# Eight-sequence gated transformer: the second group of the causal layers is normed during the first group's attention, gate biases are added later, the sequence experts run as one chain, and the loops over groups are written out

### What does this kernel compute?

```python
def _token_moe(h, gw, gb, w1, b1, w2, b2):          # a choice of 2 of 8 experts for each token
    cw = _combine_weights(h @ gw + gb)
    ...
def _seq_moe(h, gw, gb, w1, b1, w2, b2):            # one choice of 2 of 8 experts for a sequence
    cw = _combine_weights(h.mean(axis=1) @ gw + gb)
    out = jnp.zeros_like(h)
    for e in range(E):
        out = out + _ffn(h, w1[e], b1[e], w2[e], b2[e]) * cw[:, e, None, None]
    return out
for l in range(L):                                  # L = 2, D = 256, 16 heads of 16, DFF = 1024
    x = x + _attn(_ln(x, ln1_w[l], ln1_b[l]), wq[l], ...)      # causal, 112 x 112
    h = _ln(x, ln2_w[l], ln2_b[l])
    moe = _token_moe if l % 2 == 0 else _seq_moe
    x = x + moe(h, gate_w[l], gate_b[l], e_w1[l], e_b1[l], e_w2[l], e_b2[l])
```

### Which lines change?

Four things are done. In f0 and f1 the second group's first norm (in f1 also its gathered tokens' addition) is made while the first group is in attention, into another buffer (y), so that its turn can follow the first group's gate product; the first group's gate weights are computed during the second's attention. The gate bias of both groups (add_gate_bias) moves behind the second group's gate product: the first group's at once, the second's behind the routing products (f0) or the first expert pair (f1). The 16 sequence-expert pairs become one chain with the addition to x and the next layer's first norm inside it, and loads wait for earlier points. All loops over the two groups are written out on every engine, so their instructions stand in the program twice; the loop over token chunks stays.

```diff
             chunk_expert(0, 0)
             sp.wait_ge(s_scat, 16 * PAIRS)
             for r in range(1, TOK_SLOTS):
+                if r == 2:
+                    sp.wait_ge(*end["f0"])
                 chunk_expert(0, r)
...
                     if n == 2:
-                        sp.wait_ge(*end["f1"])
+                        sp.wait_ge(*p_f[1]["g_out"].at(ITERS - 1, 0, LANES - 1))
+                        sp.wait_ge(*p_f[1]["h_spread"].at(ITERS - 1, 0, LANES - 1))
                     if n >= SEQ_SLOTS:
                         sp.wait_ge(*p_m[1]["e_out"].at(0, n - SEQ_SLOTS))
                     if 2 <= n < SEQ_SLOTS:
                         sp.wait_ge(s_qw[n - 1], 48)
                     seq_expert(it, r)
-            sp.wait_ge(*end["m1"])
-            for it in range(ITERS):
-                for j in range(LANES):
-                    context("l3", it, j, p_l3x["v_out"].at(0, a3.tiles - 1, j) if it else None)
+            for j in range(LANES):
+                context("l3", 0, j, p_m[1]["gu_out"].at(0, 2 * (SEQ_ITEMS + TOP2 * (j + 1)) - 1))
+            for j in range(LANES):
+                context("l3", 1, j, p_l3x["v_out"].at(0, a3.tiles - 1, j))
...
             chain(p_l2x, 0, a2, name="l2x")
             x_rstds(g, use["f0"] + 1, 1)
             p = p_f[0]
-            with g.Fori(0, ITERS) as it:
-                norm_rstd(g, p, it, 0)
+            norm_rstd(g, p, 0, NORM_A)
+            norm_rstd(g, p, 0, NORM_B)
+            for it in range(ITERS):
                 attend_gpsimd(g, af[0], p, it)
-                norm_rstd(g, p, it, 1)
-                for j in range(LANES):
-                    g.wait_ge(*p["normed"].at(it, 2, j))
-                    g.tensor_copy(hrow[j][:, it, :], xn[j]).then_inc(p["h_kept"].sem, 1)
+                norm_rstd(g, p, 0, NORM_A2 + it)
 
             g.wait_ge(s_zero, 32)
             g.wait_ge(s_route, 8)
-            g.wait_ge(*p["h_kept"].at(ITERS - 1, 0, LANES - 1))
+            g.wait_ge(*p["normed"].at(0, f_norms(0)[NORM_B2], LANES - 1))
             for b in range(B):
...
-            for i in range(ITERS):
+            def gather(i):
                 for j in range(LANES):
                     for k in range(TOP2):
                         n = (i * LANES + j) * TOP2 + k
                         g.indirect_dma_start(tok_got[:, i, j, k, :], None, tok_outs,
                                              bass.IndirectOffsetOnAxis(ap=tok_slot[:, n:n + 1], axis=0))\
                             .then_inc(s_yg, 16)
-                if i + 1 < ITERS:
-                    g.wait_ge(s_yg, 16 * SEQ_ITEMS * (i + 1))
-            chain(p_f[1], 1, af[1], 1)
+
+            def gather_rest():
+                g.wait_ge(s_yg, 16 * SEQ_ITEMS)
+                gather(1)
+
+            p = p_f[1]
+            gather(0)
+            norm_rstd(g, p, 0, NORM_A)
+            attend_gpsimd(g, af[1], p, 0, {0: gather_rest, 1: lambda: norm_rstd(g, p, 0, NORM_B)})
+            norm_rstd(g, p, 0, NORM_A2)
+            attend_gpsimd(g, af[1], p, 1)
+            norm_rstd(g, p, 0, NORM_B2)
 
             g.wait_ge(s_wmean, 2)
-            g.wait_ge(*end["f1"])
+            g.wait_ge(*p_f[1]["g_out"].at(ITERS - 1, 0, LANES - 1))
...
+            def gate_exp(p, it):
+                act.wait_ge(*p["g_diff"].at(it))
+                act.activation(tiny[:, 1, :], tiny[:, 0, :], ACT.Exp).then_inc(p["g_exp"].sem, 1)
+
+            def keep_gate_rows(p, l, it):
+                act.wait_ge(*p["cw_turned"].at(it))
+                act.copy(gate_rows_all[l], three(bank[6][0:E2, 0:LANES * T], LANES)).then_inc(p["cwT_ready"].sem, 1)
+
+            def keep_accs(p, it):
+                for h in range(2):
+                    act.wait_ge(*p["b2_out"].at(it, 0, 2 * h + 1))
+                    act.copy(acc_pairs[it][h], three(bank[7 - h][0:T, :], 2)).then_inc(p["acc_ready"].sem, 2)
...
             for l in range(2):
                 p = p_f[l]
-                with act.Fori(0, ITERS) as it:
+                first2 = f_norms(l)[NORM_A2]
+                for it in range(ITERS):
+                    if l == 1 and it:
+                        act.wait_ge(*p["h_spread"].at(it - 1, 0, LANES - 1))
                     keep_turned_affine(act, p, it, 0, normf[:, 4 * l, :], normf[:, 4 * l + 1, :])
+                    if it:
+                        gate_exp(p, it - 1)
                     attend_scalar(act, af[l], p, it)
                     keep_turned_affine(act, p, it, 1, normf[:, 4 * l + 2, :], normf[:, 4 * l + 3, :])
                     if l == 1:
@@ -1307,32 +1363,22 @@
                             wait_first(act, *p["xT_ready"].at(it, 1, j))
                             act.copy(h2w[j][:, it, :], xT[j].rearrange("p k t -> p (k t)")).then_inc(p["h_spread"].sem, 1)
                     for j in range(LANES):
-                        wait_first(act, *p["normed"].at(it, 2 - l, j))
+                        wait_first(act, *p["normed"].at(0, first2 + it, j))
                         act.copy(accs[j][:, it, :], bank_s[j][0:T, 0:C]).then_inc(p["acc_kept"].sem, 1)
-                    act.wait_ge(*p["g_diff"].at(it))
-                    act.activation(tiny[:, 1, :], tiny[:, 0, :], ACT.Exp).then_inc(p["g_exp"].sem, 1)
-                    for j in range(LANES):
-                        act.wait_ge(*p["cw_turned"].at(it, 0, j))
-                        act.copy(E[j][0:E2, 0:T], bank_t[j][0:E2, 0:T]).then_inc(p["cwT_ready"].sem, 1)
-                    for j in range(LANES):
-                        wait_first(act, *p["b2_out"].at(it, 0, j))
-                        act.copy(accs[j][:, it, :], bank_s[j][0:T, 0:C]).then_inc(p["acc_ready"].sem, 1)
+                keep_gate_rows(p, l, 0)
+                gate_exp(p, 1)
+                keep_accs(p, 0)
                 if l == 1:
-                    with act.Fori(0, ITERS) as it:
...
+                    for n in range(ITERS * SEQ_ITEMS):
+                        seq_gelu(n)
+                        if n == 1:
+                            keep_gate_rows(p, l, 1)
+                            keep_accs(p, 1)
                     continue
                 act.wait_ge(s_rmm, 1)
                 act.copy(count, bank[0][:, 0:T]).then_inc(s_route, 1)
+                keep_gate_rows(p, l, 1)
+                keep_accs(p, 1)
...
+            def add_gate_bias(p, l, it):
+                if it == 0:
+                    pe.wait_ge(*p["g_val"].at(1, 0, LANES - 1))
+                    pe.wait_ge(s_rows2, 32)
+                else:
+                    pe.wait_ge(*p["acc_ready"].at(0, 0, LANES - 1))
+                pe.wait_ge(*p["g_cw"].at(it))
+                for j in range(LANES):
+                    last = pe.transpose(bank[6][0:E2, j * T:(j + 1) * T], gsm[:, 4 + 2 * it, j, :], ident[0:T, 0:T])
+                last.then_inc(p["cw_turned"].sem, 1)
+                for j in range(LANES):
+                    dst = bank[7 - j // 2][0:T, j % 2 * C:(j % 2 + 1) * C]
+                    pe.wait_ge(*p["acc_kept"].at(it, 0, j))
+                    if j % 2 == 0:
+                        pe.wait_ge(*p["cwT_ready"].at(it))
+                    pe.matmul(dst, ident[0:T, 0:T], accs[j][:, it, :], start=True, stop=False)
+                    pe.matmul(dst, gate_rows[l][j], rows[0:E2, 12 + l, :], start=False, stop=True)\
+                        .then_inc(p["b2_out"].sem, 1)
+
...
             for l in range(2):
-                p = p_f[l]
+                p, first, at_norm = p_f[l], (xn, y), f_norms(l)
                 if l == 1:
                     pe.wait_ge(s_wf1, 80)
-                with pe.Fori(0, ITERS) as it:
-                    turn(pe, p, it, 0, 1 - l, xn, 30)
+                for it in range(ITERS):
+                    turn(pe, p, it, 0, (at_norm[NORM_A + it]) - it * p["normed"].times, first[it], 0 if it else 30,
+                         (lambda j: p["g_val"].at(0, 0, j)) if it else None)
                     attend_tensor(pe, af[l], p, it, 0, lambda j: xT[j], None,
                                   lambda j: add_on(pe, j, row2(l, "bo"), more=accs[j][:, it, :]))
                     project_out(pe, p, it, 0, w_f[l][3], lambda j: p["o_T"].at(it, af[l].tiles - 1), onto=True)
-                    turn(pe, p, it, 1, 2 - l, xn, 14)
+                    turn(pe, p, it, 1, (at_norm[NORM_A2 + it]) - it * p["normed"].times,
...
-                    pe.wait_ge(*p["g_val"].at(it, 0, LANES - 1))
-                    for j in range(LANES):
-                        pe.wait_ge(*p["acc_kept"].at(it, 0, j))
-                        pe.matmul(bank_s[j][0:T, 0:C], ident[0:T, 0:T], accs[j][:, it, :], start=True, stop=False)
-                    keep_busy(pe, bank_t[3], 4)
-                    for j in range(LANES):
-                        pe.wait_ge(*p["g_cw"].at(it))
-                        pe.transpose(bank_t[j][0:E2, 0:T], gsm[:, 4, j, :], ident[0:T, 0:T]).then_inc(p["cw_turned"].sem, 1)
-                    for j in range(LANES):
-                        if j == 0:
```

(147 more changed lines are left out.)

210 lines of the change are left out of this document (78 added, 132 removed).

### What does the profiler show before the change?

One profiled execution on the slowest core, in us unless ns is written; L12 is line 12 of the kernel. 1 busy time (PEld: TensorE's weight loads), 2 busy tenths in 40 slices (PEclk: granted clock), 3 DMA queues, 4 the chain that ended last, 5 costly groups with the idle time before them and its releaser, 6 DMA issues.

```text
span 1804.0 us, 37368 instructions
## 1 busy us (share of the span) xinstructions
PE 1635.1 (91%) x12821; PEld 1364.3 (76%) x12821; DVE 745.8 (41%) x2693; ACT 696.2 (39%) x2196; POOL 243.6 (14%) x384
## 2 busy tenths in 40 slices
PE   7989989799999999998399969989999999999977
PEld 6777877688977677686388956768877877777765
DVE  3534454421036666665011136650024443444466
ACT  2614433222016675644123316543324443444411
POOL 2022100000002021111311141119000000000000
PEclk9999999899999999999599979989999999999998
DMA  9400011358310102200599810208830001000000
GB/s 333 163 2 1 2 38 35 105 166 287 49 50 10 44 2 84 86 1 0 192 326 312 277 53 2 94 0 281 287 120 1 1 1 36 2 2 1 1 1 20
DMA packets 103271, 156.52 MB, mean 87 GB/s; under 512 B 12231, under 2 KB 80959, under 8 KB 102535
## 3 DMA queue, kind: packets, MB, share of 16 engines
q1 hardware_dynamic: 97515, 143.53, 24.4%
q0 software_dynamic: 3552, 9.18, 1.5%
q10 hardware_dynamic: 2048, 1.84, 0.3%
HBM read 147.31 MB, written 11.67 MB: 88 GB/s over the span
## 4 chain that ended last, share of the span: by engine, by line
PE 78%; ACT 6%; DVE 5%; issue 5%; DMA 3%; POOL 2%; SPq 1%; DVEq 0%; ACTq 0%; POOLq 0%
PE psum L526 45%; PE psum L595 7%; PE psum L579 6%; PE psum L869 5%; PE psum L619 5%; ACT arena L794 3%; PE psum L497 3%; DMA moe_b<-in_moe_b 2%; PE psum L856 1%; PE psum L505 1%; POOL token_rows L1152 1%; PE psum L627 1%; SPq L938 1%; POOL stream L1180 1%; PE psum L1568 1%
## 5 line engine op out<-in xcount | busy, mean ns | idle before, releaser
L794 ACT ACTIVATE arena<-arena,rowmin 112x375 f32<-112x375 f32 (+1 forms) x584 | 292.8, 508 | 177.9 <-DVE rowmin L713 177.9
L526 PE MATMUL psum<-arena,region 128*128 128x112 f32 (+2 forms) x1920 | 321.4, 325 | 5.5 <-DMA arena<-in_ctxT 2.2
L526 PEld LDWEIGHTS psum<-arena,region 128*128 128x128 f32 x1920 | 258.9, 194 | 67.7 <-issue 5.2
L526 PE MATMUL psum<-region,arena 128*125 128x128 f32 (+5 forms) x1696 | 242.2, 294 | 9.7 <-DVE arena L2096 3.9
L526 PEld LDWEIGHTS psum<-region,arena 128*125 128x125 f32 (+2 forms) x1696 | 207.1, 183 | 43.6 <-issue 18.4
L595 PEld LDWEIGHTS psum<-identity,arena 112*125 112x125 f32 (+1 forms) x1240 | 142.1, 177 | 61.9 <-ACT arena L794 18.4
L595 PE MATMUL psum<-identity,arena 112*125 112x112 f32 (+1 forms) x1240 | 169.4, 279 | 16.8 <-ACT arena L806 5.5
L497 PE MATMUL psum<-identity 128*128 128x128 f32 x1112 | 144.8, 290 | 30.5 <-DMA token_rows<-arena,token_slots 24.0
L497 PEld LDWEIGHTS psum<-identity 128*128 128x128 f32 x1112 | 139.3, 204 | 40.5 <-DMA token_rows<-arena,token_slots 24.1
L526 PE MATMUL psum<-arena 128*128 128x128 f32 (+4 forms) x896 | 138.0, 312 | 0.0
L579 PE MATMUL psum<-arena 32*112 32x375 f32 (+3 forms) x912 | 132.7, 477 | 0.1
(11 more groups left out here) (266 smaller groups left out, 1875.5 us busy)
## 6 DMA issues: line engine op xcount, KB each, us to landing
stream<-in_moe_w SPq DMA_DIRECT2D x36, 1024.0 KB, 7.4
arena<-in_moe_w SPq DMA_DIRECT2D x36, 1024.0 KB, 7.4
arena<-in_ctxT SPq DMA_DIRECT2D x32, 375.0 KB, 3.9
stream<-in_e_wg SPq DMA_DIRECT2D x8, 512.0 KB, 4.3
stream<-in_e_wu SPq DMA_DIRECT2D x8, 512.0 KB, 5.5
stream<-in_e_wd SPq DMA_DIRECT2D x8, 512.0 KB, 6.6
region<-in_e_wg SPq DMA_DIRECT2D x8, 512.0 KB, 7.3
region<-in_e_wu SPq DMA_DIRECT2D x8, 512.0 KB, 7.7
```

Source lines behind the costliest of these rows:

```text
L526: last = pe.matmul(dst, l, r, start=(i == 0), stop=(i == n - 1))
L794: last = act.activation(e, e, ACT.Exp, bias=rowmin[:, j, n:n + 1], scale=-1.0, accum_out=rowsum[:, j, h:h + 1])
```

### How fast was the old version?

| what | before |
|---|---|
| time, median of 3 runs | 1809.35 us (1805.29 to 1818.06) |
| the profiled execution: time, span | 1805.45 us, 1804.0 us |
| instructions | 37368 |
| TensorE busy | 1635.1 us (91%) |
| VectorE busy | 745.8 us (41%) |
| ScalarE busy | 696.2 us (39%) |
| GpSimd busy | 243.6 us (14%) |
| mean granted TensorE clock, share of full speed | 0.957 |
| chain that ended last: PE, ACT, DVE, issue, DMA, POOL | 78%, 6%, 5%, 5%, 3%, 2% |

### Faster or slower?

The edit saved 1.7% of the run time.

The changed kernel takes 1781.67 us (median of 4 runs, 1777.78 to 1784.46) beside 1811.46 us (1805.29 to 1818.06) before: ratio 0.9833, 95% interval 0.9811 to 0.9855, about 30 us less. The profiled execution before was 6 us under its kernel's median and the one after 3 us over its own, so the two traces differ by only 21.0 us (span 1804.0 and 1783.0). TensorE's busy time hardly moves (1635.1 to 1638.3 us), although 88 filler products fewer are issued (1112 to 936 records of that group; an fp32 product shows as two records in these profiles, and x28 or x36 counts records), and the granted clock falls from 0.957 to 0.948.

A forecast was written before the change was run, and what follows sets the result against it. Latency between groups of four sequences, not TensorE throughput, was taken to bound the causal layers; -26 -5 -6 -1 -3 +7 +4 = -30 us, perhaps -3 more, from 1809 gives 1776 us, 8 times in 10 between 1758 and 1798.

The forecast's parts named there:

- The main step: Seams between the two groups in both causal layers: each gives up about 13 us, together 26 us less.
- the step behind the last expert: From the last expert's end to the third layer's first projection: input now normed ahead, so 6 us less.
- the end of the first causal layer: Routing there no longer waits for the second bias: perhaps 3 us less.
- The gather step: Between the causal layers, GpSimd serves the first group's norm before issuing the second eight gathers: about 5 us less.
- The loops written out: Other loops written out, all over the kernel, are covered by TensorE work: 3 us less allowed for all.
- the way that was feared to end slower: Straight code fetched while expert weights load stalls engines at several places; with delayed attention steps, ends near 1830 us.
- The bias inside the expert chain: Second causal layer: bias products done later, inside the expert chain, take about 4 us of TensorE.
- the two halves of the expert pairs join: Seam between the two groups of experts gives 1.3 us, entered in the sum as 1 us less.
- The VectorE work moved into attention: Norm, gate weights and token adds inside attention: about 7 us per layer, half exposed, 7 us given back in all.
- the other way that was feared to end slower: VectorE work between attention steps delays every later step; with code fetching, eats the gain and ends near 1830 us.

### Why the prediction held

The forecast was 1776 us with a range of 1758 to 1798; 1781.67 us came out. The main step was right. Several smaller ones were wrong in both directions and nearly cancelled, so that the forecast came within 6 us of the result is in part luck.

The 30 us have two sources of about the same size. With only the loops written out, the kernel before took 14 us less (ratio 0.9924); the new order brings the other 16 (0.9833). The new order itself gains far more than that and gives more than half of it back. Of both changes together, between the traces of before and after, 21.0 us apart, the seams give 29.7 us, the gathers 5.2, the step behind the last expert 7.2 and the part ahead of the causal layers 5.3. Against that the attention stretches grow by 9.7 us, the stretch of the expert pairs by 10.4, the end of the first causal layer by 4.2, and the scatter and token experts, which the forecast left out, by 1.9.

The main cause of what the new order gains is the gap that TensorE spent between the two groups of four sequences in the causal layers. The forecast put it at 26 us: two seams of about 15.4 us each after the gate product, of which 2 would stay. (It read 60 filler products in one of them; the row counts records, and they are 30.) In the second layer the 15.4 us became 1.6. The two seams, from the first group's projection to the second group's first one, shrank from 23.7 to 8.0 us and from 25.3 to 11.3 us, 29.7 us in all. With only the gate weights and the gate bias put back between the two groups, the seams were 22.2 and 25.3 us again and the kernel took 1800.92 us, 0.9928 of before, no better than the old order with its loops written out (1797.9 us, 0.9924). With only the norm put back, they were 14.6 and 19.2 us and the kernel took 1785.23 us. So both work: with the gate work and the bias out, a seam falls to 14.6 and 19.2 us, and with the norm ahead as well to 8.0 and 11.3. That the first of these runs gained nothing does not show that the norm ahead is worthless by itself: the bias block in its new form took 10.6 us in the first layer's seam at a granted clock of 0.50, where the old one had taken 6.9, and 2.8 us more passed before it could begin.

The gather step (about 5 us, as GpSimd serves the norm before it issues the second group's gathers) measured 5.2 us in the traces (25.2 to 20.0). The step behind the last expert (6 us, as the next layer's input is normed ahead) measured 7.2 us (8.6 to 1.4), of which the loops alone gave 0.9. No run took either of the two out by itself.

The loops written out were mis-sized: 3 us were allowed, because TensorE's work was thought to cover them. The kernel before with nothing else changed took 1797.9 us against 1813.6, 14 us less by the ratio of 0.9924 (0.9896 to 0.9951), and its trace was 8.4 us shorter. 5.8 of these lie ahead of the causal layers, where the chain of waits ran through 2.28 and 2.79 us at loop ends in which VectorE waited for nothing shown. This also answers the way that was feared to end slower, that straight code has to be fetched and stalls engines: the queues that carry instructions moved 1.97 MB before, 1.92 MB with the loops alone written out and 1.90 MB in the changed kernel, and no loss showed.

The end of the first causal layer had the wrong sign. The forecast took 3 us off, as routing no longer waits for the second group's bias; but the first group's bias had been put ahead of routing in its place. The stretch grew from 20.2 to 24.4 us. With that bias moved behind the routing products it took 15.3 us, and the kernel 1770.6 us, 11 us below the changed one.

The bias inside the expert chain was put at 4 us, with 1 us gained as the two halves of the expert pairs join. The stretch from the last projection to the last expert product grew by 10.4 us instead (133.7 to 144.1). With the bias of the second layer left out that stretch was 124.2 us and the kernel took 1758.8 us: the bias costs 19.9 us there for both groups, at a granted clock of 0.50 for the first block and half of the second. No wait for expert weights hides it.

The VectorE work moved into attention was put at 7 us exposed in all; the four attention stretches grew by 9.7 us. This was the other way that was feared to end slower, and it came, without eating the gain. The second groups', which now hold the first groups' gate weights, grew by 1.6 and 1.3 us (49.0 to 50.6, 48.8 to 50.1). The first groups' attention grew by 4.0 and 2.8 us against before (58.6 to 62.6, 49.4 to 52.2), and by 7.1 and 3.2 us against the same kernel without the norm ahead (55.5 and 49.0). In the first layer this ate the seam's gain: 70.6 us for group and seam with the norm ahead, 70.1 without. The norm stood ahead of the first steps. There TensorE waited for VectorE, busy 1.57 of the 2 us from 718 to 720, and its granted clock was then 0.50 from 721 to 730 us (0.62 over 718 to 730). With the norm between the later steps instead, the clock was 1.00 there, the first group took 57.6 us, and the kernel 1774.35 us.

The Trainium skill says in TensorE: Matmul & The Clock Gate, What's actually happening, that the array's default state is throttled and activity releases the throttle; the trace agrees, in that the stretch at 0.50 begins behind a point where TensorE was left waiting. Waiting alone does not tell when the clock falls: with the norm put back behind the gate product, TensorE was busy only 4.71 of the 6 us from 743 to 749, and the clock was 1.00 there and behind it.

What is left open: the profiled execution of before was at its fast end (1805.45 us against a median of 1811.46), so that 9 of the 30 us that the timed runs show are in no pair of traces, and 5 of the 14 us of the loops are of that kind. What VectorE does in the 2.28 and 2.79 us at the loop ends is open as well. Of the 7.1 us by which the norm lengthens the first layer's first group, 5.0 go with its place (62.6 to 57.6 us); how much of them is the clock and how much TensorE's waiting no run here tells.

### What carries over to other kernels?

When a gap between two groups has several causes, list what fills it before and after: here the norm's 6 us left one seam and a slower form of the bias work put as much back. Write the loops out in a run of their own before crediting a new order, as here they made nearly half of the gain. Work that is moved out of a seam is still paid where it lands, so look for a place where its engine really stands idle (here behind the routing products, under the scatter) before placing it ahead of another dependency. Work slipped under another engine's chain belongs where that chain has slack, not ahead of its first step, where TensorE idles and then runs slowly for a while.

### What was not expected of the hardware?

**Two kinds of products in turn.** In add_gate_bias a product over 112 rows (the partitions that are summed over) and one over 8 now take turns. Each shows as two records (x2); PEld is its weight load. Timeline of the changed kernel, 1205 to 1222 us, then 1184 to 1200 us (start, length, engine, line, operation):

```profile
1212.24 0.66 PE L1610 MATMUL psum<-arena,identity 112*112 112x256 f32 x2 [0.70 <-ACT arena L1331]
...
1212.83 0.68 PE L1611 MATMUL psum<-rows,arena 8*112 8x256 f32 x2
1213.44 0.27 PEld L1610 LDWEIGHTS psum<-arena,identity 112*112 112x112 f32 x2 [0.34 <-issue]
1213.44 0.69 PE L1610 MATMUL psum<-arena,identity 112*112 112x256 f32 x2
```

```profile
1190.77 1.19 PE L1611 MATMUL psum<-rows,arena 8*112 8x256 f32 x2
...
1191.89 1.20 PE L1610 MATMUL psum<-arena,identity 112*112 112x256 f32 x2
```

and of the kernel before, 841 to 862 us, where the same products stand kind by kind:

```profile
848.44 3.57 PE L1568 MATMUL psum<-arena,identity 112*112 x8 [0.34 <-DVE gate_small L1934]
...
853.43 1.95 PE L1577 MATMUL psum<-rows,arena 8*112 8x256 f32 x8
```

A product follows the last one after 0.61 us (1212.83 to 1213.44, granted clock 0.99) or 1.12 us (1190.77 to 1191.89, granted clock 0.50, that is the lower level of 1.2 GHz). Kind by kind one took 1.95 / 4 = 0.49 us at a clock of 1.00 and 3.57 / 4 = 0.89 us at 0.54. The changed kernel also has products of one kind that take turns between two lines, all over 112 rows; L873 and the L878 behind it add to the same region of PSUM. Timeline, 816 to 822.4 us:

```profile
816.92 1.06 PE L878 MATMUL psum<-arena,identity 112*112 112x256 f32 x2
...
817.78 1.06 PE L873 MATMUL psum<-rows,identity 112*112 112x256 f32 x2
...
818.63 1.06 PE L878 MATMUL psum<-arena,identity 112*112 112x256 f32 x2
...
821.11 0.59 PE L878 MATMUL psum<-arena,identity 112*112 112x256 f32 x2
821.33 0.39 PEld L873 LDWEIGHTS psum<-rows,identity 112*112 112x112 f32 x2
821.55 0.59 PE L873 MATMUL psum<-rows,identity 112*112 112x256 f32 x2
...
821.98 0.59 PE L878 MATMUL psum<-arena,identity 112*112 112x256 f32 x2
```

These follow one another after 0.86 and 0.85 us at a granted clock of 0.50 and after 0.44 and 0.43 us at 1.00, so neither loading weights for each product nor adding twice to one region makes the difference of 0.26 and 0.17 us for a product. The weight loads show where it goes: at 821.33 the load begins 0.22 us ahead of its product, while the one before it still runs; at 1213.44 load and product begin together. That the change between 112 and 8 rows is what holds the load back is argued; no run put the products in another order. The Trainium skill, TensorEngine Tiling (Array Packing), Key Properties, says that a change of tiling mode drains the engine, which would fit; whether these products change the mode no run here shows.

**VectorE behind GpSimd.** The changed kernel lets GpSimd start on the last layer's weights at the gate product instead of at the layer's end. Timeline, 1199 to 1207 us:

```profile
1193.79 14.20 POOL L1219 TENSOR_SCALAR region<-region 128x2048 f32<-128x2048 f32 x2
1193.89 7.08 DVE L1988 TENSOR_SCALAR tiny<-tiny 112x4 f32<-112x4 f32 x1
1201.00 0.18 DVE L1990 RECIPROCAL tiny<-tiny 112x4 f32<-112x4 f32 x1
1201.21 4.21 DVE L1992 TENSOR_TENSOR tiny<-tiny 112x4 f32<-112x4 f32 x1
...
1205.96 2.06 DVE L2003 COPY moe_weight<-tiny 112x8 f32<-112x8 f32 x1
```

An instruction on 112 x 4 numbers took 7.08 us, which is about one of GpSimd's two (14.20 / 2); the next two slow ones took 4.21 and 2.06 us. At the end of the first layer the same three took 0.17, 0.16 and 0.16 us. RECIPROCAL between them was not held. In the changed kernel this was hidden, since TensorE took up the second bias only at 1210.99. With the first bias back at the seam it became the wait of 5.74 us: TensorE stood still until VectorE had the second group's gate weights.

The Trainium skill says in SBUF — State Buffer, SBUF: two separate sides, that VectorE and GpSimd share one pair of ports and that it is an exclusive lock, held for a whole instruction, for VectorE instructions in a two-port mode, or with two inputs in SBUF against a GpSimd instruction that reads SBUF. The trace agrees for two of the three: the 7.08 us end at 1200.97, where GpSimd's second instruction begins (1200.92), and the 2.06 us at 1208.02, where its third does (1208.0). The 4.21 us end at 1205.42, in the middle of GpSimd's second, so a hold to the end of the instruction is not what was measured there.
